# Second key maximum moved behind four key passes, fifth pass split; self weights turned in the output stage

### What is the reference?

```python
# L0 cross attention: 16 heads of 64, 256 queries and 4096 context rows per batch, 2 batches
k = context @ Wk_eff                      # float32 accuracy, by high and low parts
s = q @ k.T * 64 ** -0.5
out = softmax(s, axis=-1) @ v
...
# L1 cross attention, its end
x = x + layernorm(out @ Wo + bo + Qp) * gamma + beta
# L1 self attention: 16 heads of 16, 256 tokens per batch, w_q, w_k, w_v, w_o of 256 x 256
q, k, v = (layernorm(x) @ w.T for w in (w_q, w_k, w_v))
y = softmax(rope(q) @ rope(k).T / 4) @ v
x = x + y @ w_o.T
```

### What was edited?

In the L0 attention, in double steps whose chunk qualifies (`beside_next_keys`: second half of the queries, units from the third on, not the last chunk of a unit, not beside the turning of the second batch's context), the second `max` pair moves from the end of one double step to the next one, behind the first four key passes. The fifth key pass becomes two 64-row products of 256 columns, one per row half; the second stands behind the first six products of the first score step and waits on a semaphore of the first (`k_even`).

In L1, the 16 weight transposes move from a stage of their own to the end of TensorE's stream in the output stage, with four ScalarE copies of 512 columns ahead of its square root; the buffers get a fixed place. In the self attention the second half of batch 1's maxima alternates with the first four exponentials of batch 0, and the negated maxima go out in 2 DMAs a batch, not 8.

```diff
+def high_half(cB, c, parity):
+    rows = slice(0, CB) if parity == 0 else slice(CB, P)
+    chunk = cB[rows, c * CHUNK:(c + 1) * CHUNK]
+    return chunk.rearrange("p (g two n) -> p g two n", two=2, n=P)[:, :, parity, :]
...
+def beside_next_keys(m, c, i):
+    turned = [turned_at(c) for c in range(CHUNKS)]
+    return i == 1 and m > 1 and c < CHUNKS - 1 and keys_at(m, c) not in turned
...
             for i in range(2):
-                top[g if m > 1 else first_maxima_at(c, i)].append(("max", m, c, i))
+                if beside_next_keys(m, c, i):
+                    visit[g + 1].append(("max", m, c, i))
+                else:
+                    top[g if m > 1 else first_maxima_at(c, i)].append(("max", m, c, i))
...
-                    for piece in ahead[g] + top[g][:1]:
+                    for piece in visit[g] + ahead[g] + top[g][:1]:      # VectorE
...
+                def fifth_pass(m, c, parity):
+                    out = psum[:, 0, :].rearrange("p (g two n) -> p g two n", two=2, n=P)[:, :, parity, :]
+                    return pe.matmul(out, wk_p[rows(parity), m % 2, 3, :], high_half(cB, c, parity),
+                                     start=False, stop=parity == 1)
...
-                        for k, (part, operand) in enumerate(PASSES):
+                        passes = PASSES if beside is None else PASSES[:4]
+                        for k, (part, operand) in enumerate(passes):
...
-                        last.then_inc(k_done, 1)
+                        if beside is None:
+                            last.then_inc(k_done, 1)
+                        else:
+                            wait_for_maximum(beside)
+                            for h in range(2):
+                                last = maximum(beside, h)
+                            last.then_inc(m_done, 1)
+                            fifth_pass(m, c, 0).then_inc(k_even, 1)
...
+                    first = 0
+                    if visit[g]:
+                        first = 3
+                        product(0, 1)
+                        for pair in range(first):
+                            product(pair, 0)
+                            if pair < first - 1:
+                                product(pair + 1, 1)
+                        pe.wait_ge(k_even, sum(1 for earlier in range(g + 1) if visit[earlier]))
+                        _, own, c = ahead[g][0]
+                        fifth_pass(own, c, 1).then_inc(k_done, 1)
+                    for pair in range(first, 6):
+                        for h in range(2):
+                            last = product(pair, h)
                     last.then_inc(s_done, 1)
...
                     last.then_inc(y_done, 1)                            # output stage, TensorE
+                for semaphore, count in w_self.loads:
+                    pe.wait_ge(semaphore, count)
+                for i in range(4):
+                    for c in range(DC):
+                        for r in range(DC):
+                            last = pe.transpose(psum[:, 4 + i, (c * DC + r) * P:(c * DC + r + 1) * P],
+                                                w_self.raw[:, i, r, c * P:(c + 1) * P], core.ident[:, :])
+                    last.then_inc(w_turned, 1)
...
+                for i in range(4):                                      # output stage, ScalarE
+                    act.wait_ge(w_turned, i + 1)
+                    kept = w_self.woT[:, :, :] if i == 3 else w_self.qkvT[:, :, i * D:(i + 1) * D]
+                    act.activation(kept, psum[:, 4 + i, :].rearrange("p (c n) -> p c n", c=DC), ACT.Copy).then_inc(w_kept, 1)
                 act.wait_ge(chain, 3 * TT)
                 act.wait_ge(qp_biased, 1)
                 act.activation(std[:, :], moments[:, :, 1], ACT.Sqrt, bias=eps[:, :]).then_inc(std_ready, 1)
...
-        turned_weights(core, items, "self", s.loads)
...
-        items = tops[0] + [("turn", 0)] + tops[1] + [("turn", 1)] + exps[0] + exps[1]
+        AHEAD = len(tops[1]) // 2
+        both = [item for two in zip(exps[0], tops[1][AHEAD:]) for item in two]
+        items = tops[0] + [("turn", 0)] + tops[1][:AHEAD] + both + [("turn", 1)] + exps[0][len(both) // 2:] + exps[1]
...
-                    for j in range(HEAD_PAIRS):
-                        rows = turned_parts[3 * HD1:3 * HD1 + GD + 1:GD, 0, j, tokens]
-                        sp.dma_start(rows.bitcast(F32), neg_turned[2 * j:2 * j + 2, tokens].bitcast(F32)).then_inc(neg_in[b], 16)
+                    for h in range(2):
+                        row = 3 * HD1 + GD * h
+                        sp.dma_start(turned_parts[row:row + 1, 0, :, tokens].bitcast(F32),
+                                     neg_turned[h * HEAD_PAIRS:(h + 1) * HEAD_PAIRS, tokens].bitcast(F32)).then_inc(neg_in[b], 16)
```

More of the change, by code:

```diff
@@ L632, in shifted_behind_values, with turned_at @@
     return step % 2 == 1 and any(g == values_at(quad, c) for quad in range(1, UNITS // 2) for c in range(TWOS))
+def turned_at(c):
+    return (PAIRS - 2) * TWOS + c
+def beside_next_keys(m, c, i):
+    turned = [turned_at(c) for c in range(CHUNKS)]
+    return i == 1 and m > 1 and c < CHUNKS - 1 and keys_at(m, c) not in turned
 def pieces_of_double_steps():
-    ahead, top, behind = ({g: [] for g in range(FIRST, END)} for _ in range(3))
+    ahead, visit, top, behind = ({g: [] for g in range(FIRST, END)} for _ in range(4))
     for m in range(1, UNITS):
@@ L645, in pieces_of_double_steps @@
             for i in range(2):
-                top[g if m > 1 else first_maxima_at(c, i)].append(("max", m, c, i))
+                if beside_next_keys(m, c, i):
+                    visit[g + 1].append(("max", m, c, i))
+                else:
+                    top[g if m > 1 else first_maxima_at(c, i)].append(("max", m, c, i))
     for c in range(CHUNKS):
-        behind[(PAIRS - 2) * TWOS + c] += [("turn_a", 0, c), ("turn_b", 0, c)]
+        behind[turned_at(c)] += [("turn_a", 0, c), ("turn_b", 0, c)]
     for quad in range(1, UNITS // 2):
@@ L651, in pieces_of_double_steps @@
             behind[values_at(quad, c)] += [("values", quad, c)]
-    return ahead, top, behind
+    return ahead, visit, top, behind
 def first_pieces():
@@ L674, in l0_attention @@
     Q_SLOTS = 3
-    ahead, top, behind = pieces_of_double_steps()
+    ahead, visit, top, behind = pieces_of_double_steps()
     in_bank0 = [("keys", 0, CHUNKS - 2), ("spread", 0), ("keys", 1, 0)]
@@ L680, in l0_attention @@
         in_bank0 += [piece for piece in behind[g] if piece[0] in ("turn_a", "keys")]
-        in_bank1 += top[g] + [piece for piece in behind[g] if piece[0] == "turn_b"]
+        in_bank1 += visit[g] + top[g] + [piece for piece in behind[g] if piece[0] == "turn_b"]
     previous = {**dict(zip(in_bank0[1:], in_bank0)), **dict(zip(in_bank1[1:], in_bank1))}
@@ L704, in l0_attention @@
         k_done, v_done = sem("k_done"), sem("v_done")
+        k_even = sem("k_even_tiles_done")
         k_hi = sem("k_hi")
@@ L1063, in wait_for_bank, with wait_for_maximum, maximum, prepare @@
                         pe.wait_ge(ctx_lo, 2 * at[0] + (2 if kind == "turn_b" else 1))
-                def prepare(piece, alone=False):
+                def fifth_pass(m, c, parity):
+                    out = psum[:, 0, :].rearrange("p (g two n) -> p g two n", two=2, n=P)[:, :, parity, :]
+                    return pe.matmul(out, wk_p[rows(parity), m % 2, 3, :], high_half(cB, c, parity),
+                                     start=False, stop=parity == 1)
+                def wait_for_maximum(piece):
+                    _, m, c, i = piece
+                    wait_for_bank(piece)
+                    pe.wait_ge(m_read, (m * CHUNKS + c) * 2 + i)
+                    pe.wait_ge(k_hi, m * CHUNKS + c + 1)
+                def maximum(piece, h):
+                    _, m, c, i = piece
+                    return pe.matmul(psum[:, 1 + h, :], q_hi[rows(h), m % Q_SLOTS, i * P:(i + 1) * P],
+                                     keys[rows(h), m % 2, 0, columns_of(c)], start=True, stop=True)
+                def prepare(piece, alone=False, beside=None):
                     kind, bank = piece[0], bank_of(piece, alone)
@@ L1130, in spread_maxima, with scores @@
                     last.then_inc(spread, 1)
-                def scores(m, step):
+                def scores(m, step, g=FIRST):
                     bank = 4 + 2 * (step % 2)
@@ L1138, in scores, with product @@
                     products = ((0, q_hi[:, m % Q_SLOTS, :]), (0, q_lo[:, m % 2, :]), (1, q_hi[:, m % Q_SLOTS, :]))
[L1139 to L1145, removed]
+                    def product(pair, h):
+                        (part, queries), j = products[pair // 2], pair % 2
+                        kt = 2 * step + j
+                        return pe.matmul(psum[:, bank + h, j * L:(j + 1) * L],
+                                         keys[rows(h), m % 2, part, kt * P:(kt + 1) * P], queries[rows(h), :],
+                                         start=False, stop=False, skip_group_check=True)
```

(26 more changed lines are left out.)

### What did one profiled run look like?

The page is one execution under the profiler, slowest core; times in us unless marked ns, Lnnn a source line. Parts: engine busy times, 40 slices in busy tenths (PEclk is TensorE's granted clock), DMA queues, the critical chain, the costliest instruction groups (busy, mean ns, idle before and its releaser), DMA issues. The chain is left out here.

```text
span 1854.6 us, 33396 instructions
## 1 busy us (share of the span) xinstructions
PE 1662.7 (90%) x13492; PEld 1147.1 (62%) x13492; DVE 896.2 (48%) x1379; ACT 1180.1 (64%) x1484; POOL 722.5 (39%) x368
## 2 busy tenths in 40 slices
PE   5889999999999999999999776969999999767795
PEld 2566777767667676777766445657445744344684
DVE  3465565565655656565551354456002600274585
ACT  1247777777767777777773333337998799624484
POOL 2007666676555867666684022021000100110344
PEclk9899999999999999999998888879999999977798
DMA  5470000000301200000030200025662555400594
GB/s 181 130 244 7 2 18 7 18 7 7 93 17 64 97 7 19 2 18 7 1 91 1 68 0 1 21 85 126 132 103 57 132 84 95 129 1 2 179 314 160
DMA packets 95127, 126.43 MB, mean 68 GB/s; under 512 B 22968, under 2 KB 74016, under 8 KB 90880
## 3 DMA queue, kind: packets, MB, share of 16 engines
q1 hardware_dynamic: 91712, 120.66, 23.9%
q0 software_dynamic: 768, 2.10, 0.3%
q10 hardware_dynamic: 2496, 1.54, 0.3%
HBM read 76.79 MB, written 26.48 MB: 56 GB/s over the span
## 5 line engine op out<-in xcount | busy, mean ns | idle before, releaser
L814 POOL TENSOR_TENSOR sums<-sums,probs 128x1024 f32<-128x1024 f32 x223 | 531.5, 2383 | 245.4 <-ACT probs L850 228.9
L927 DVE TENSOR_REDUCE part_max<-psum_banks 128x2 f32<-128x1024 f32 (+1 forms) x256 | 312.4, 1223 | 123.0 <-PE psum_banks L1111 119.4
L868 ACT ACTIVATE psum_banks<-shift 128x1024 f32<-128x1024 f32 x256 | 258.1, 1032 | 16.8 <-DVE shift L948 11.3
L850 ACT ACTIVATE probs<-psum_banks 128x1024 f32<-128x1024 f32 x240 | 233.6, 1022 | 49.4 <-PE psum_banks L1143 49.1
L2893 ACT ACTIVATE probs<-psum_banks,k_inv_norm 128x1024 f32<-128x1024 f32 x256 | 258.0, 1257 | 2.0 <-PE psum_banks L2908 2.0
L1158 PE MATMUL psum_banks<-probs,values 128*64 128x256 f32 x2048 | 251.9, 388 | 0.0
L1143 PE MATMUL psum_banks<-q_hi,keys 64*128 64x256 f32 x2048 | 200.7, 294 | 0.7 <-ACT psum_banks L868 0.7
L919 DVE TENSOR_TENSOR keys<-psum_banks,keys 128x512 fp32r<-128x512 f32 x128 | 88.5, 692 | 216.7 <-ACT keys L827 216.7
L1158 PEld LDWEIGHTS psum_banks<-probs,values 128*64 128x64 f32 x2048 | 136.5, 138 | 85.0 <-issue 27.9
L1143 PEld LDWEIGHTS psum_banks<-q_hi,keys 64*128 64x128 f32 x2048 | 150.2, 187 | 46.4 <-issue 42.3
L2920 PE MATMUL psum_banks<-probs,values 128*32 128x256 f32 x2048 | 166.0, 396 | 2.9 <-ACT probs L2893 2.9
(11 more groups left out here) (492 smaller groups left out, 2708.3 us busy)
## 6 DMA issues: line engine op xcount, KB each, us to landing
k_pairs<-keys SPq DMA_DIRECT2D x192, 128.0 KB, 4.2
c_parts<-ctx_parts SPq DMA_DIRECT2D x48, 256.0 KB, 3.6
w_gate_up<-in_L_ffn_gate_proj_w SPq DMA_DIRECT2D x15, 512.0 KB, 4.6
w_gate_up<-in_L_ffn_up_proj_w SPq DMA_DIRECT2D x15, 512.0 KB, 5.7
w_down<-in_L_ffn_down_proj_w SPq DMA_DIRECT2D x15, 512.0 KB, 7.2
wk_pair<-wkv_parts SPq DMA_DIRECT2D x16, 256.0 KB, 2.9
wv_quad<-wkv_parts SPq DMA_DIRECT2D x8, 512.0 KB, 4.0
ctx_parts<-cA_hi SPq DMA_DIRECT2D x2, 2048.0 KB, 11.2
```

Source lines behind the costliest of these rows:

```text
L814: pool.tensor_tensor(sums[:, :, :, :], probs[:, 0, :, :, :] if step == 1 else sums[:, :, :, :], probs[:, step % SLOTS, :, :, :], ALU.add). ...
L850: act.activation(probs[:, step % SLOTS, :, :, :], scores, ACT.Exp, scale=SCALE0).then_inc(p_ready, 1)
L868: act.activation(psum[:, bank:bank + 2, :].rearrange("p h (k q) -> p h k q", q=L), shift[:, m % 2, :, None, :].to_broadcast([P, 2, 2, L]), ...
L927: dve.tensor_reduce(part_max[:, :, i, c], psum[:, bank:bank + 2, 0:width], AX, ALU.max).then_inc(m_read, 1)
```

### How fast was the old version?

| | |
|---|---|
| Time, median of 3 (range) | 1856.43 us (1854.83 to 1857.15) |
| Profiled execution: time, span | 1856.33 us, 1854.6 us |
| PE busy | 1662.7 us (90%) |
| ACT busy | 1180.1 us (64%) |
| DVE busy | 896.2 us (48%) |
| POOL busy | 722.5 us (39%) |
| PE busy from 60 to 1130 us (L0 attention) | 1009.18 of 1070 us, granted clock 0.97 |
| ACT, DVE, POOL busy from 60 to 1130 us | 697.80, 592.56, 611.51 us |
| PE busy from 1620 to 1640 us (self weights, layernorm) | 13.11 of 20 us, granted clock 0.67 |

### What was expected?

TensorE was taken to bound the L0 attention. About 0.24 us in each of 91 double steps (22 us), 1.5 us in L1 and 4.5 us in the self attention sum to 28 us: 1828 us, range 1812 to 1844.

### Faster or slower?

The kernel now needs 0.85% less time.

| | before | whole change |
|---|---|---|
| Time, median (range) | 1856.79 us (1854.83 to 1860.19) | 1842.68 us (1839.12 to 1843.56) |
| Ratio to before, 95% interval | | 0.9915 (0.9898 to 0.9931) |
| Profiled span | 1854.6 us | 1841.8 us |
| First to last full-width key pass of the L0 attention | 850.5 us | 839.5 us |

The account below looks back on a forecast made before the run.

Parts of the forecast that it names:

- The bound: L0 attention: bound by TensorE, busy for 1009 of the 1070 us from 60 to 1130 us; other engines have room.
- The move, 0.18 us in each of 91 double steps: L0 attention: second maximum holds TensorE 0.43 us, priced at 0.25 inside the 64-row stream; gain about 0.18.
- The split, 0.06 us net: L0 attention: fifth key pass takes 0.25 us at full width, 0.13 as two halves; 0.12 gained, 0.06 off for waiting.
- The wait of the second half for the first, 0.06 us: L0 attention: TensorE waits on its own first half, six products (0.38 us) behind it; 0.06 us off, an estimate.
- L1, 6 us: L1: weight stage 4.3 us less, square root 2 to 4 back, 1.5 gained; self attention maxima beside exponentials, 4.5 gained.
- The slower end: L0 attention: first-half wait also stops weight loads, keys late; at 0.40 us a double step, about 1860 us; chance slower 0.06.

### Why the prediction held its range and was twice too large

The main cause of the gain, and of its size: in the L0 attention, moving the second maximum (two 64-row products) to the next double step takes about 0.19 us out of a double step (TensorE's work for 512 keys of a pair of heads), but only where no value projection follows it, and only if VectorE's read of that maximum is hidden. The split of the fifth key pass hides that read, though only just. Between the first and the last key pass the kernel went from 850.5 to 839.5 us. With the move alone it took 860.6 us there, with the split alone 848.6, and with the move alone and a read of half the columns 841.6.

That the time came out inside the range is in part luck. The forecast priced the split only by its own 0.06 us; without it the same move made the kernel slower by 7 us.

**The bound** was named rightly: inside a usual double step the trace shows no idle time of TensorE, before or after. But the forecast also said that the other engines have room, read from their busy shares, and that failed. Three reads and writes of other engines stand within about 0.1 us of TensorE's turn, and become the limit when the order changes: VectorE's read of the maximum, which was tried, and by the traces ScalarE's copy of the keys and ScalarE's shift.

**The move, 0.18 us in each of 91 double steps.** The forecast took the second maximum at 0.43 us where it stood and 0.25 in its new place. The size is right where it applies. 42 of the 91 have no value piece (a part of the value projection at the end of the step), and there the step fell from 5.52 to 5.33 us by the move alone with the read cut to half, and to 5.30 with the whole change. In the other 49 the value piece begins with 64-row products of its own; the maximum stood beside them already, and the switch between 128-row and 64-row work, some 0.1 us, is only handed on to them: 7.64 became 7.62 us. With the 49 left as they were, the kernel took 1841.85 us, and 841.6 us between the key passes. This is the step that failed most: one double step, without a value piece, was taken for all. With the steps as measured the sum is 42 times 0.22 and 49 times 0.02, 10 us; 11.0 were measured, and 22 forecast.

The price of a switch shows in the starts. A key pass of 512 columns inside its stream takes 0.23 us. The moved pair, also of 512 columns, with 128-row work ahead of it, takes 0.34; the first maximum, with 128-row work behind it, took 0.32 before the change; the second maximum, with such work on both sides, took 0.43. The page "TensorEngine Tiling (Array Packing)" of the Trainium skill, section Key Properties, says that a change of the tiling mode drains TensorE. The traces agree that each change costs, about 0.1 us; a drain as such they don't show.

**What was left out: the read of the moved maximum.** It was not in the sum, neither as a cost nor as the way to a slower end. Both maxima share two banks. Once moved, the second one has only the scores, 1.43 us of products, between itself and the first, and VectorE needs 1.23 us to read it and about 0.5 to begin. With the move and unsplit key passes the scores and the first maximum together lost 0.2 us a step to that, and the kernel took 1863.62 us, slower than before; with the reads of the moved maxima cut to half their columns, 0.69 us, it took 1841.64. The same page of the Trainium skill, section PSUM Bottleneck, says that tiling speeds up TensorE but not the emptying of its banks; here the trace agrees: the longer read costs the difference between 860.6 and 841.6 us.

**The split, 0.06 us net.** The forecast saved 0.12 us by running the fifth key pass as two halves, and took off 0.06 for a wait. By itself the split brought 0.03 us in a step without a value piece and nothing in the others, 1.9 us in all. Its real part is another: it adds one 64-row product of 0.12 us on each row half between the two maxima, and that covers the read. So it was worth 21 us beside the moved maximum (860.6 to 839.5) and 1.9 without it. Sums that add the parts up miss this.

**The wait of the second half for the first, 0.06 us.** No run shows its price alone. By the trace of the change one row half runs 0.08 us behind the other, and the first maximum takes 0.42 us instead of 0.32. But VectorE's read accounts for as much: the weight load of the first maximum starts 0.07 us behind the end of the read, and from that load to the next 128-row product it takes 0.46 us, just as in the kernel without the split, which has no lag. Putting the second half four products later removed the lag, but cost 10 us between the key passes, by the trace since the keys reached ScalarE too late for the first maximum, which then took 0.43 us. The whole change with the shorter read would tell lag and read apart; it was not run.

**L1, 6 us.** The forecast gained 1.5 us from moving the weight transposes and 4.5 from running maxima of the self attention beside exponentials. With only the L0 part changed the kernel took 1845.78 us, so L1 gave 3.1, roughly. By the two traces the weight stage gave 2.55 and the overlap 3.27. Between them, from the first projection to the first score product, 0.92 us were lost (28.23 against 27.31), and 1.69 us went back in the output product of the self attention, whose granted clock was 0.50 (1.2 GHz) for some 3 us instead of 1.00 (2.4 GHz) throughout. From the first maxima to the transposes ahead of that product the mean clock was 0.70 before and 0.73 after, which doesn't tell the two apart; why the clock differed stays open. It is no single event: the product took 5.41 us in five of six profiles with the changed L1, and 3.72 in both with L1 as before.

**The slower end,** about 1860 us, was to come from the wait for the first half, with keys coming late to ScalarE on top. Late keys did cost 10 us when the second half was put later, but the kernel stayed faster than before (1853.02 us). What made it slower than before, with the move alone, was VectorE's read, which the forecast didn't name.

### What carries over to other kernels?

When products of another shape are moved, look at their neighbours in every kind of step, not in one: a switch of shape that a neighbour needs anyway is not saved. And when a result is moved closer to the next one that uses its banks, put the reading engine's time into the sum; the split, with one more product of 0.12 us between them, decided here between 7 us lost and 14 gained. Such waits hide in the record of a busy engine: from 150 to 930 us the view of waits shows 0.7 us in two waits for the line of the first maximum, before the change, after it and with the move alone. The distance of the starts, kind by kind, shows them, and so does the start of the weight load, if it always comes equally far behind the end of another engine's work (here 0.07 us behind VectorE's read).

### What did the runs show of the hardware?

Two 64-row products on the two row halves need not run in step: in the changed kernel one half ran 0.08 us behind the other through more than a microsecond of score products, without slowing them. With the split alone, where VectorE's read was over more than a microsecond earlier, the lag of 0.09 us showed up as time when 128-row work followed: the first maximum ahead of it took 0.41 us. Where the lag was gone by then, it took 0.32.

A switch of ScalarE's tables in the output stage cost the load of 1.28 us and nothing more: the copy ahead of it ended at 1606.21, the load ran from 1606.22, and the square root began at 1607.52. The Trainium skill, page "ScalarE: Activation LUTs", section What ACT_TABLE_LOAD costs, gives the same 1.28 us and about 1.38 us more for a drain; the trace shows no such drain here.
